# Graph attention with layer norm: first product in whole streams, an earlier type check on TensorE, another order in the last group

## The edit

The first product runs in streams of 512 columns in place of 256, through `y_product` with the first two column chunks in turn. In the second product the type check stands behind four of the nine (chunk, k) steps (the first chunk and one step of the second), not behind six. In the last group tile 0 is normalised by ScalarE instead of VectorE, GpSimd does the second pair of the group before ahead of the last group's tiles, the stores are issued in plain order, and the row sums of the last softmax stand ahead of `h_low`.

```diff
@@ -254,7 +254,7 @@
         last_shift = sem("last_shift")
         last_ready = sem("last_ready")
         PAIR = T // 2
-        BY_ACT = 1
+        BY_ACT = (0, 1)
         SOFT = 6
         PB = 1 + Q
         AGG = 2 * H
@@ -359,16 +359,14 @@
                     sp.wait_ge(ln_ready, T * g + t + 1)
                     store_tile(g, t)
 
-            store_pair(0)
-            sp.wait_ge(last_ready, 1)
-            store_tile(GROUPS - 1, 0)
-            store_pair(1)
-            sp.wait_ge(last_ready, 2)
-            store_tile(GROUPS - 1, 2)
-            sp.wait_ge(ln_ready, T * (GROUPS - 1) + 1)
-            store_tile(GROUPS - 1, BY_ACT)
-            sp.wait_ge(last_ready, 3)
-            store_tile(GROUPS - 1, 3)
+            for n in range(2):
+                store_pair(n)
+            for t in BY_ACT:
+                sp.wait_ge(ln_ready, T * (GROUPS - 1) + t + 1)
+                store_tile(GROUPS - 1, t)
+            for t in range(2, T):
+                sp.wait_ge(last_ready, t - 1)
+                store_tile(GROUPS - 1, t)
             sp.wait_ge(out_stored[0], 16 * (GROUPS // 2 - 1 + T))
             sp.wait_ge(out_stored[1], 16 * (GROUPS // 2 - 1 + T))
 
@@ -444,11 +442,11 @@
                     pool.wait_ge(ln_ready, T * (GROUPS - 2))
                 pool.tensor_tensor(rstd[:, s, t:t + 1], var_last[:, t:t + 1], minus_half[:, t:t + 1],
                                    ALU.pow).then_inc(last_scale, 1)
-                if t == BY_ACT:
+                if t in BY_ACT:
                     pool.wait_ge(last_scale, t + 1)
                     pool.tensor_tensor(mean_rstd[:, t:t + 1], mean_var[:, t, 0:1], rstd[:, s, t:t + 1],
                                        ALU.mult).then_inc(last_shift, 1)
-                    pool.wait_ge(last_shift, 1)
+                    pool.wait_ge(last_shift, 2 * t + 1)
                     pool.tensor_tensor(shift[:, s, t:t + 1], mean_rstd[:, t:t + 1], minus_one[:, t:t + 1],
                                        ALU.mult).then_inc(last_shift, 1)
 
@@ -460,9 +458,9 @@
             pair_mean(GROUPS - 2, 0)
             pair_scale(GROUPS - 2, 0)
             pair_mean(GROUPS - 2, 1)
+            pair_scale(GROUPS - 2, 1)
             last_tile_scale(0)
             last_tile_scale(1)
-            pair_scale(GROUPS - 2, 1)
             last_tile_scale(2)
             last_tile_scale(3)
 
@@ -571,7 +569,7 @@
             def last_result(t):
 
                 s = (GROUPS - 1) % 2
-                act.wait_ge(last_shift, 2)
+                act.wait_ge(last_shift, 2 * t + 2)
                 act.activation(y[:, s, t, :], y[:, s, t, :], ACT.Identity, bias=shift[:, s, t:t + 1],
                                scale=rstd[:, s, t:t + 1]).then_inc(ln_ready, 1)
 
@@ -649,7 +647,8 @@
             pair_variances(GROUPS - 2, 1)
             pair_result(GROUPS - 2, 0)
             pair_result(GROUPS - 2, 1)
-            last_result(BY_ACT)
+            for t in BY_ACT:
+                last_result(t)
 
 
         @block.vector
@@ -900,8 +899,6 @@
                     tile_stats(0, o, t)
                     aggregate_stats(t)
                     variance(t)
-                    if t == 2:
-                        normalise(0)
                 normalise(2)
                 normalise(3)
 
@@ -981,10 +978,10 @@
                 turn_probs(0, o)
                 add_residual(0, o - 1, 1)
                 residual(0, o, slice(T // 2, T))
+                softmax_sums(0, o)
                 h_low(0, o)
                 for t in range(2, T):
                     add_residual(0, o - 1, t)
-                softmax_sums(0, o)
 
             dve.memset(ones[:, :], 1.0).then_inc(ones_ready, 1)
             dve.memset(embT[DEP:DEP + 1, :], 1.0).then_inc(zeroed, 1)
@@ -1112,21 +1109,6 @@
                                   stop=True).then_inc(gt_pe, 1)
                     pe.wait_ge(gt_act, 2 * TILES)
 
-            def first_product():
-
-                HW = GW // 2
-                xT_hi, xT_lo = xT_hi2[:, 0], xT_lo2[:, 0]
-                halves = [(c, n, k) for cs in ((0, 1), (2,)) for n in range(2) for k in range(K) for c in cs]
-                for c, n, k in halves:
-                    pe.wait_ge(xT_lo_ready, k + 1)
-                    pe.wait_ge(g_lo_ready, max(c, k) + 1)
-                    cols, of = slice(c * P, (c + 1) * P), slice(n * HW, (n + 1) * HW)
-                    mm = three_passes(wide[c][:, of], k, (
-                        (g_hi[:, k, cols], xT_hi[:, k, of]), (g_hi[:, k, cols], xT_lo[:, k, of]),
-                        (g_lo[:, k, cols], xT_hi[:, k, of])))
-                    if n == 1 and k == K - 1:
-                        mm.then_inc(y_done, 1)
-
             def three_passes(dst, k, pairs):
 
                 for n, (lhs, rhs) in enumerate(pairs):
@@ -1140,17 +1122,19 @@
                 order += [(n, K - 1) for n in range(early)]
                 return order + [(n, k) for n in range(early, count) for k in range(K)]
 
-            def y_product(i, o, chunks=range(K)):
+            def y_product(i, o, part=slice(0, K * K)):
                 g, s = group(i, o), o % 2
                 xT_hi, xT_lo = xT_hi2[:, s], xT_lo2[:, s]
-                for c, k in in_turn(K, 1):
-                    if c not in chunks:
-                        continue
+                for c, k in in_turn(K, 2 if o == 0 else 1)[part]:
                     if c == 0:
                         pe.wait_ge(xT_lo_ready, K * g + k + 1)
+                        if o == 0:
+                            pe.wait_ge(g_lo_ready, k + 1)
                     if k == 0:
 
-                        if o == 1:
+                        if o == 0:
+                            pe.wait_ge(g_lo_ready, c + 1)
+                        elif o == 1:
                             pe.wait_ge(yT_ready, c + 1)
                         else:
                             pe.wait_ge(h_lo_ready, AGG * (g - 2) + c + 1)
@@ -1254,11 +1238,9 @@
 
             def step(i, o):
                 if o == 1:
-                    y_product(i, o, range(K - 1))
+                    y_product(i, o, slice(0, K + 1))
                     general_path()
-                    y_product(i, o, (K - 1,))
-                elif o == 0:
-                    first_product()
+                    y_product(i, o, slice(K + 1, K * K))
                 else:
                     y_product(i, o)
                 if o == 0:
```

## The program it belongs to

```python
adj = dep_type_matrix != 0
dep_emb = dep_emb_table[dep_type_matrix]
hi_t = einsum('bid,de->bie', h, W1_w[:HID])[:, :, None, :] + einsum('bijd,de->bije', dep_emb, W1_w[HID:]) + W1_b
hj_t = einsum('bjd,de->bje', h, W2_w[:HID])[:, None, :, :] + einsum('bijd,de->bije', dep_emb, W2_w[HID:]) + W2_b
relevance = sum(hi_t * hj_t, axis=-1)
A = softmax(where(adj, relevance, -1e9), axis=2)
h_syn = relu(einsum('bij,bjd->bid', A, h) @ gcn_w + gcn_b)
out = layernorm(h + h_syn @ Wo_w + Wo_b)
```

## Where the time went without the edit

| | before |
|---|---|
| median of 3 runs | 383.83 us (382.05 to 386.15) |
| profiled execution | 383.64 us |
| its span | 381.8 us |
| TensorE busy, share of the span | 371.4 us, 97% |
| VectorE | 283.9 us, 74% |
| ScalarE | 210.6 us, 55% |
| GpSimd | 31.3 us, 8% |
| chain that ended last, by engine | TensorE 90%, VectorE 4% |

### Profiler output for the unedited kernel

How to read it: one execution, slowest core, us unless ns; L and a number is a source line. 1 busy time by engine, 2 the same in 40 slices (tenths; PEclk the granted TensorE clock), 3 DMA queues, 4 the chain that set the end, 5 groups by cost and what they waited for, 6 DMA issues and landing times.

```text
span 381.8 us, 10285 instructions
## 1 busy us (share of the span) xinstructions
PE 371.4 (97%) x3980; PEld 341.8 (90%) x3980; DVE 283.9 (74%) x555; ACT 210.6 (55%) x498; POOL 31.3 (8%) x99
## 2 busy tenths in 40 slices
PE   8999899999999999999999999999999999999993
PEld 7697889899998989999898999989899998989992
DVE  1787987685968768696886859688686968756796
ACT  3473437455565745656564555656455565644563
POOL 1000000101010010101001010100101010010113
PEclk9999999999999999999999999999999999999998
DMA  8999424253524524362452536245243532220304
GB/s 214 228 205 277 110 51 115 84 89 126 120 84 135 116 82 83 112 135 82 130 117 82 86 116 128 82 132 115 82 86 114 129 84 83 83 85 8 135 28 165
DMA packets 60985, 43.16 MB, mean 113 GB/s; under 512 B 42910, under 2 KB 60832, under 8 KB 60960
## 3 DMA queue, kind: packets, MB, share of 16 engines
q1 hardware_dynamic: 60528, 42.23, 44.6%
q10 hardware_dynamic: 432, 0.59, 0.5%
HBM read 30.23 MB, written 12.58 MB: 112 GB/s over the span
## 4 chain that ended last, share of the span: by engine, by line
PE 90%; DVE 4%; DMA 1%; SPq 1%; issue 1%; POOL 1%; ACT 0%; POOLq 0%; DVEq 0%
PE turn L1133 50%; PE wide L1133 26%; PE ps_score L1197 6%; PE wide L1249 6%; DMA x_in<-in_x 1%; DVE y L871 1%; PE turn L1249 1%; DVE xT L762 1%; SPq L290 0%; DVE xT_lo L911 0%; SPq L294 0%; DVE probT L782 0%; DVE xT_lo L768 0%; DVE stats L878 0%; POOL rstd L445 0%
## 5 line engine op out<-in xcount | busy, mean ns | idle before, releaser
L580 ACT ACTIVATE yT<-wide,u_col 128x512 f32<-128x512 f32 x48 | 33.0, 689 | 81.1 <-PE wide L1133 81.1
L926 DVE TENSOR_TENSOR xw<-turn,xw_bias 128x385 f32<-128x385 f32 x64 | 35.7, 559 | 48.9 <-PE turn L1133 48.8
L1133 PE MATMUL turn<-gw_hi,xT_hi 128*128 128x386 f32 x192 | 66.7, 347 | 0.0
L1133 PE MATMUL turn<-gw_lo,xT_hi 128*128 128x386 f32 x192 | 65.2, 339 | 0.0
L1133 PE MATMUL turn<-gw_hi,xT_lo 128*128 128x386 f32 x192 | 65.1, 339 | 0.0
L1133 PE MATMUL turn<-wo_hi,h_hi 128*128 128x384 f32 x180 | 60.3, 335 | 0.0
L1133 PE MATMUL turn<-wo_hi,h_lo 128*128 128x384 f32 x180 | 60.2, 334 | 0.0
L1133 PE MATMUL turn<-wo_lo,h_hi 128*128 128x384 f32 x180 | 60.2, 334 | 0.0
L1133 PE MATMUL wide<-xT_hi,g_hi 128*128 128x512 f32 (+1 forms) x153 | 58.9, 385 | 0.2 <-DVE g_lo L659 0.2
L1133 PE MATMUL wide<-xT_lo,g_hi 128*128 128x512 f32 (+1 forms) x153 | 58.5, 382 | 0.0
L1133 PE MATMUL wide<-xT_hi,g_lo 128*128 128x512 f32 (+1 forms) x153 | 58.3, 381 | 0.0
(11 more groups left out here) (132 smaller groups left out, 587.9 us busy)
## 6 DMA issues: line engine op xcount, KB each, us to landing
x_res<-in_x SPq DMA_DIRECT2D x16, 768.0 KB, 4.7
x_in<-in_x SPq DMA_DIRECT2D x60, 192.0 KB, 4.2
out<-y SPq DMA_DIRECT2D x14, 768.0 KB, 3.6
adj_sb<-in_adj SPq DMA_DIRECT2D x4, 512.0 KB, 9.2
out<-y SPq DMA_DIRECT2D x8, 192.0 KB, 1.9
y<-in_x SPq DMA_DIRECT2D x4, 192.0 KB, 7.9
w_d<-in_L_gnn_W_w ACTq DMA_DIRECT2D x3, 192.0 KB, 4.0
w_d<-in_L_gnn_W_w SPq DMA_DIRECT2D x3, 192.0 KB, 3.8
```

The costliest lines, as they stand in the source:

```text
L580: act.activation(yT[:, c, :], wide[c][:, :], ACT.Identity, bias=u_col[:, c:c + 1]).then_inc(yT_ready, 1)
L926: dve.tensor_tensor(xw[:, t, 0:D + 1], turn[t][:, 0:D + 1], xw_bias[:, :], ALU.add).then_inc(xw_ready, 1)
L1133: mm = pe.matmul(dst, lhs, rhs, start=(k == 0 and n == 0), stop=(k == K - 1 and n == 2))
```

## Expected

The prediction took TensorE, busy 97% of the span, to bound the kernel, with VectorE setting the end. Its terms -0.55 - 1.0 - 0.5 = -2.05 us gave 381.8 us, range 380.2 to 384.2.

## On the chip

The edit saved 0.61% of the run time.

The changed kernel takes 381.48 us (median, 381.36 to 382.25) against 383.76 us (382.05 to 386.15): ratio 0.9939, 95% interval 0.9914 to 0.9964, so 2.3 us or 0.6% faster. Its profiled execution took 381.48 us, with a span of 379.7 us against 381.8.

The account below looks back on a forecast made before the run.

Parts of the forecast that it names:

- First product: TensorE's first product: twelve whole streams, about 2.9 us, cover the wait for g_lo; 7.35 us becomes about 6.8, so -0.55.
- Type check: TensorE's second product: jumping six streams (1.4 us) earlier gives late instructions longer to arrive; about -1.0 us, between 0 and -1.7.
- The forecast's way to a slower kernel: TensorE's type check: fewer queued streams expose register load and jump, some 1 us; late instructions cost another 1.7; 385.5 us.
- Last group: End of kernel: VectorE loses tile 0's normalisation (0.47 us) and early row sums (0.41); TensorE sets last addition; about -0.5 us.

## Looking back

### Why the prediction was right in its sum and wrong in its terms

**The measured outcome.** The change saves 2.3 us (ratio 0.9939, 0.9914 to 0.9964), 2.1 between the two spans. The main cause is the last group. With that part alone, TensorE's program being as before, the kernel took 382.35 us against 383.45, and the time from the last scores to the end of the span fell from 27.87 to 26.52 us, as in the changed kernel (26.54). The other 0.77 us lie ahead of the last group. 0.47 of them are work that the shorter first product took from behind a stall; the rest lies within what the end of that stall varies by. Moving the type check brought nothing: alone it gave a ratio of 0.9991 (0.9965 to 1.0017).

**First product, forecast -0.55.** The forecast was that whole streams would cover TensorE's wait for the low part of G (`g_lo`), and that the time won there would reach the end in full. The first half was right: 12 whole streams last past the moment when g_lo is ready, the wait is gone, and the product ends 22.10 - 15.37 = 6.73 us behind its first matmul, not 7.35. The second half was not. TensorE stalls some 15 us later without a releaser, for 1.72 us before and 1.53 after. In the two kernels that enter the first product at 15.3 to 15.4 us TensorE reaches the aggregation 0.56 us earlier but leaves the stall only 0.22 us earlier (39.64 against 39.86). In others, which entered it at 16.1 to 16.2 us, it left at 39.86 to 40.33. An earlier arrival is thus largely waited away. The sure gain comes from the program's length: with 27 matmuls fewer ahead of it the stall stands 34 records of the aggregation later (a float32 matmul leaves two records), behind the 66th and not the 32nd, and 0.69 us of work is left behind it in place of 1.16. With only the first product changed, and the check in its old place, the stall stood at the same 66th record; but it ended at 40.16 us, the last scores ended only 0.21 us earlier than before, and the timed comparison, 0.9980 (0.9932 to 1.0028), doesn't resolve the part. So the size of the term came out near the forecast (0.69 us at the first scores, 0.77 at the last), for a reason that it did not name, and only 0.47 of it is shown to be the change's.

**Type check, forecast -1.0.** This is the step that failed. The forecast took the 1.72 us stall for instructions fetched late behind the jump over the general path, to be shortened by jumping earlier. With the check moved alone the stall stayed at the same record, 1.70 us long. With the check taken out of TensorE's program altogether it was still 1.45 us. With the two residual loads (1.5 MB) issued at 42.3 us rather than at 29.0, on the changed kernel, it was gone and the span was 378.7 us. So the traffic is needed and the jump is not: the DMA engines move 368 GB/s between 36 and 38 us, and the page counts the queues of kind instruction on the same 16 engines. The Trainium skill ("Runtime: NRT & Kernel Launch", "Instruction fetch mechanics") says that each sequencer fetches its program in 16 KiB blocks through a DMA queue of its own, ahead of execution. The page of the profile agrees as far as it goes: one instruction queue, q8, moved 0.28 MB in 17 packets, 16.5 KB each, before, and 0.26 MB in 16 after. The same section warns that a taken branch outside the fetched window forces a fetch; this case's stall is not that one, as it stayed without the branch.

The traces show when such a packet starts, as the DMA view counts a packet in the window in which it starts. The q8 row (packets, MB, their time as a share of 16 engines) in windows of 0.1 us: the changed kernel from 37.1 us, the same without the type check from 39.4, and the same with the loads later from 34.8:

```profile
q8 instruction: 1, 0.02, 70.7%
```

```profile
q8 instruction: 1, 0.02, 73.3%
```

```profile
q8 instruction: 1, 0.02, 78.2%
```

With still narrower windows (all in us):

| kernel | q8 packet starts | aggregation starts | stall ends | from packet to end of stall |
|---|---|---|---|---|
| before | 37.48 | 37.44 | 39.86 | 2.38 |
| check moved alone | 37.75 | 37.94 | 40.33 | 2.58 |
| last group alone | 37.48 | 37.89 | 39.86 | 2.38 |
| first product alone | 37.62 | 37.61 | 40.16 | 2.54 |
| changed | 37.13 | 36.88 | 39.64 | 2.51 |
| changed, without check | 39.43 | 37.26 | 41.82 | 2.39 |
| changed, loads later | 34.89 | 37.43 | no stall | |

In all six kernels that stall TensorE goes on 2.4 to 2.6 us behind the start of this packet, also where the stall stands elsewhere and ends 2 us later. (The other instruction queue, q14, keeps no such distance: 2.6 us before, 4.3 without the check.) With the loads out of the way the packet starts 2.5 us ahead of the aggregation, and in three executions that reached the aggregation only at 43.0 to 43.4 us, with the loads through, 3.8 us ahead. So the instructions do come late, behind the data loads and not behind the jump. Two steps of this are inferred: the profile does not name the engine that q8 serves, and no run shows whether the block is asked for late or waits in the queue. The stall also sits at a fixed place of the program (32, 32 and 32 records in three kernels with the old TensorE length, 66 and 66 in the two with the shorter first product, the 46th record of the scores without the general path), which fits blocks of one size.

The forecast's way to a slower kernel, the check itself showing as some 1 us once fewer streams are queued ahead of it, did not come: in the changed kernel the chain has the 27 matmuls of the second product in one piece, 6.47 us long, as before. No run shows that 1 us on TensorE.

**Last group, forecast -0.5.** The forecast was that VectorE, freed of tile 0's normalisation and of the row sums in front of the first addition, would wait for TensorE's last product. The mechanism was right and the size was not: 1.33 us. TensorE's last matmul ends 21.2 us behind the last scores in both kernels; the last addition of VectorE followed it by 0.77 us before and by 0.04 after, and so moved from 21.95 to 21.23 us behind the last scores. The forecast charged 0.2 us for the row sums ahead of the low part of h (`h_low`); they cost none, because VectorE had 0.47 us idle there waiting for ScalarE. With the sums moved alone h_low started after 13.23 us (13.24 before) and the last normalisation ended 0.41 us earlier; 0.31 are left for tile 0's move to ScalarE, which no run made alone. The other 0.61 us are stores, which the forecast left out. Before, GpSimd scaled the second pair of the group before only behind tiles 0 and 1 of the last, so ScalarE finished that pair at 377.76 us and four of eight stores were issued within 1.8 us at the very end:

```profile
377.79 1.81 SPq L354 DMA_DIRECT2D out<-y  x4
```

The span ended 3.00 us behind the last normalisation, and 2.39 after the change. With GpSimd's order alone changed it was 2.52.

**The sum.** Forecast -0.55 - 1.0 - 0.5 = -2.05 us; in the profiled executions about -0.77 (0.47 of it shown to be the change's), 0 and -1.33. The total came out right by luck: a term that was not there was made up for by one that was less than half of what the last group brought.

### What to carry to other kernels

A stall with no releaser that comes once, while loads fill the DMA queues, can be the program itself arriving late: look at the DMA share ahead of it and at the time at which the packets of the instruction queues start, and move loads that nobody needs yet, before touching the branch. Time won ahead of such a stall may be waited away in it; in this case what counted was the work that no longer stood behind it (0.69 us left in place of 1.16).

At the end of a kernel count everything from a common event (here the last scores), read the stores as a resource of their own, and look for idle slots of the engine that ends last: work that fits into one is free (here the row sums, 0.41 us earlier at the end).

### What the runs showed that was not expected

**A late start.** The times of the kernel before scatter from 381.56 to 388.09 us. The profiled execution with only the row sums moved shows one source of this (windows: length, TensorE busy, weight loads, VectorE, ScalarE, GpSimd, granted clock, DMA share, GB/s):

```profile
5.00:10.00 5.00, 2.94 (x16) 2.38 (x16) 0.00 (x0) 1.33 (x4) 0.00 (x0) 0.80 1.24 204
...
12.00:14.00 2.00, 2.00 (x4) 1.01 (x3) 1.25 (x2) 0.00 (x0) 0.00 (x0) 0.50 1.10 312
```

TensorE was busy 2.94 of these 5 us (4.49 in the profiled execution of before), the granted clock then fell to 0.50, its 1.2 GHz level, up to 18 us, and the first product began at 21.69 us, not at 15.3. That execution took 387.53 us. With only the first product changed one profiled execution began it at 21.57 us as well, with early matmuls as long as these (the same two into `ps_score` take 1.49 us in both), though the clock read 1.00 in every window looked at. Such starts are larger than anything this change does, so parts of it are better read inside a trace than from medians.

**No stall behind a late start.** The three profiled executions that reached the aggregation at 43.0 to 43.4 us, when the loads were through, had no stall in it. In them the packet of the instruction queue q8 started at 39.2 to 39.6 us, 3.8 us ahead of the aggregation.
